# Graph attention layer: the gathers name 6252 rows of the table and 6251 of x, and one raw tile is gathered in two pieces

### What is the reference?

```
h = max(layernorm(x), 0)
h_src, h_dst = h @ W_src.T, h @ W_dst.T
e  = leaky_relu(e_src[src] + e_dst[dst]);  a  = softmax of e  over the edges of one dst
h_edge = X_edge @ W_edge.T
e2 = leaky_relu(e_edge + e_dst[dst]);      a2 = softmax of e2 over the edges of one dst
out = x + h_dst + segment_sum(a * h_src[src], dst) + segment_sum(a2 * h_edge, dst)
```

### What was edited?

Both gathers are given a source that names fewer rows: of the table the first 6252 of 6400, of x the first 6251 of 6272. All indices that are used lie below 6251. The last raw tile (the 24th) is gathered by two indirect DMAs, of 124 and of 4 rows; the indices of the 4 rows are loaded by a DMA of their own into partitions 0 to 3 of a small tile. VectorE's wait for the last four raw tiles counts five gathers.

```diff
+RAW_HELD = 124
...
+        idx_rest = sb("idx_rest", [P - RAW_HELD, 2], I32)
...
+        x_rows = nodes + 1 + nodes % 2
+        table_rows = nodes + (4 - nodes) % 8
...
+            c, k = divmod(RAW - 1, TILES)
+            sp.dma_start(idx_rest[:, :], src_t[RAW_HELD:P, c * TILES + k:c * TILES + k + 2]).then_inc(S["idx_rest_in"], 16)
             for k in range(2, len(x_parts)):
                 load_x(k)
...
             def raw_gather(r):
                 c, k = divmod(r, TILES)
-                g_.indirect_dma_start(out=rows[:, c, k, 0:P], out_offset=None, in_=x[:, :],
-                                      in_offset=bass.IndirectOffsetOnAxis(ap=idx[:, c, k:k + 1], axis=0)
+                held = RAW_HELD if r == RAW - 1 else P
+                g_.indirect_dma_start(out=rows[0:held, c, k, 0:P], out_offset=None, in_=x[0:x_rows, :],
+                                      in_offset=bass.IndirectOffsetOnAxis(ap=idx[0:held, c, k:k + 1], axis=0)
                                       ).then_inc(raw_sem[r // QUAD], 16)
+                if held < P:
+                    g_.wait_ge(S["idx_rest_in"], 16)
+                    g_.nop(nofuse=True)
+                    g_.indirect_dma_start(out=rows[held:P, c, k, 0:P], out_offset=None, in_=x[0:x_rows, :],
+                                          in_offset=bass.IndirectOffsetOnAxis(ap=idx_rest[:, 0:1], axis=0)
+                                          ).then_inc(raw_sem[r // QUAD], 16)
...
                     held = edges_in(c, t)
-                    g_.indirect_dma_start(out=rows[0:held, q, t, :], out_offset=None, in_=table[:, :],
+                    g_.indirect_dma_start(out=rows[0:held, q, t, :], out_offset=None, in_=table[0:table_rows, :],
...
                 if some[0] >= node_tiles:
-                    v.wait_ge(raw_sem[b - len(quad)], 16 * QUAD)
+                    v.wait_ge(raw_sem[b - len(quad)], 16 * (QUAD + (b == len(quads_all) - 1)))
```

More of the change, by code:

```diff
@@ L224, in gnn_program @@
             weights_ready rescale_ready diag_ready factors_ready wt_ready msg_ready
-            agg_done agg_out carried final_link half_result result_ready windows_out part_link part_ready quarter_ready
+            agg_done agg_out carried final_link half_result result_ready windows_out part_link part_ready idx_rest_in quarter_ready
             any_fill any_in any_ids any_fetched any_turned any_z any_zt any_spread any_logits any_below any_exps
```

### What did one profiled run look like?

One profiled execution on the slowest core, in us unless ns is written; L12 is line 12 of the kernel. 1 busy time (PEld: TensorE's weight loads), 2 busy tenths in 40 slices (PEclk: granted clock), 3 DMA queues, 4 the chain that ended last, 5 costly groups with the idle time before them and its releaser, 6 DMA issues.

```text
span 1014.4 us, 21888 instructions
## 1 busy us (share of the span) xinstructions
PE 894.2 (88%) x5608; PEld 748.5 (74%) x5608; DVE 796.4 (79%) x2177; ACT 347.5 (34%) x793; POOL 747.4 (74%) x797
## 2 busy tenths in 40 slices
PE   5889899999999988888998899889898988898897
PEld 4787777787877777766776777677677867776686
DVE  7787788888888777867787777777677867777886
ACT  6942233343323323322342333233322322332231
POOL 6777777777777777777777777777777777777770
PEclk9999999999999999999999999999989999999999
DMA  9769454454544444543454454345444544444430
GB/s 260 235 187 323 140 160 133 122 170 117 168 122 135 154 118 125 165 117 115 133 157 116 117 155 135 115 120 161 126 115 127 164 117 117 141 149 115 119 77 20
DMA packets 116188, 143.67 MB, mean 142 GB/s; under 512 B 39872, under 2 KB 97104, under 8 KB 109888
## 3 DMA queue, kind: packets, MB, share of 16 engines
q1 hardware_dynamic: 90704, 88.99, 27.6%
q0 software_dynamic: 25024, 54.35, 20.8%
q10 hardware_dynamic: 432, 0.00, 0.0%
HBM read 126.80 MB, written 16.46 MB: 141 GB/s over the span
## 4 chain that ended last, share of the span: by engine, by line
POOL 50%; issue 19%; PE 16%; DVE 9%; SPq 2%; DMA 1%; ACT 1%; POOLq 0%; DVEq 0%; ACTq 0%
POOL rows L560 48%; PE proj_ps L657 6%; PE agg_ps L708 6%; POOL rows L531 2%; PE turn_ps L645 1%; SPq L432 1%; SPq L431 1%; PE agg_ps L718 1%; DVE msg L1133 1%; DVE msg L1130 1%; DVE wt_ps L1214 1%; DVE run_max L1215 1%; PE agg_ps L628 1%; DVE wt_ps L1181 1%; DVE run_max L1182 1%
## 5 line engine op out<-in xcount | busy, mean ns | idle before, releaser
L560 POOL DMA_INDIRECT rows<-table,idx x758 | 717.7, 947 | 232.0 <-issue 229.8
L708 PE MATMUL agg_ps<-msg,hot_memory 128*128 128x264 f32 x1564 | 412.9, 404 | 0.6 <-DVE xn L1269 0.6
L708 PEld LDWEIGHTS agg_ps<-msg,hot_memory 128*128 128x128 f32 x1564 | 291.5, 199 | 43.7 <-DVE xn L1269 0.8
L657 PE MATMUL proj_ps<-w_edge_t,xe 128*128 128x132 f32 x1564 | 271.2, 310 | 0.2 <-ACT turned L853 0.2
L657 PEld LDWEIGHTS proj_ps<-w_edge_t,xe 128*128 128x128 f32 x1564 | 239.9, 191 | 12.8 <-ACT turned L853 0.5
L853 ACT ACTIVATE turned<-turn_ps 128x512 bf16<-128x512 f32 x196 | 116.7, 596 | 352.2 <-PE turn_ps L645 343.7
L865 ACT ACTIVATE he<-proj_ps 128x432 f32<-128x432 f32 (+1 forms) x293 | 138.6, 490 | 104.4 <-PE proj_ps L658 104.3
L658 PE MATMUL proj_ps<-window,turned 128*128 128x12 bf16 x782 | 133.7, 171 | 0.0
L645 PE MATMUL turn_ps<-ident,hot_memory 128*128 128x128 f32 x782 | 126.2, 285 | 0.0
L1041 DVE TENSOR_TENSOR hot_memory<-wt_ps,rel 128x1024 f32<-128x1024 f32 x98 | 118.9, 1215 | 0.1
L1133 DVE TENSOR_TENSOR msg<-he,wt_ps 128x1024 f32<-128x1024 f32 (+1 forms) x100 | 118.8, 1188 | 0.0
(11 more groups left out here) (137 smaller groups left out, 854.6 us busy)
## 6 DMA issues: line engine op xcount, KB each, us to landing
xe<-edge SPq DMA_DIRECT2D x49, 1024.0 KB
rows<-table,idx POOLq DMA_INDIRECT x758
runs<-dst_runs SPq DMA_DIRECT2D x49, 192.0 KB
base_rows<-base SPq DMA_DIRECT2D x98, 64.0 KB
out<-result SPq DMA_DIRECT2D x94, 64.0 KB
table<-hot_memory SPq DMA_DIRECT2D x12, 272.0 KB
base<-xn SPq DMA_DIRECT2D x3, 1024.0 KB, 10.6
out<-xn SPq DMA_DIRECT2D x3, 1024.0 KB
```

Source lines behind the costliest of these rows:

```text
L560: g_.indirect_dma_start(out=rows[0:held, q, t, :], out_offset=None, in_=table[:, :], in_offset=bass.IndirectOffsetOnAxis(ap=idx[0:held, id ...
L657: pe.matmul(proj_ps[n % 2][:, o:o + ROW], xe[:, q, t, :], w_edge_t[:, :], start=True, stop=True)
L708: pe.matmul(agg_ps[s][:, 0:G * GC], hot[:, q, t, :], msg[:, t, :, :].rearrange("p g k -> p (g k)"), start=(t == s * HALF), stop=False)
```

### What were the times without the change?

| | before |
|---|---|
| time, median of 3 runs | 1016.14 us (1015.44 to 1017.96) |
| profiled execution: time, span | 1016.27 us, 1014.4 us |
| TensorE busy | 894.2 us (88%) |
| VectorE busy | 796.4 us (79%) |
| GpSimd busy | 747.4 us (74%) |
| ScalarE busy | 347.5 us (34%) |
| DMA packets, hardware queue of SyncE | 90704, 27.6% of 16 engines' span |
| DMA packets, software queue of GpSimd | 25024, 20.8% of 16 engines' span |
| mean granted TensorE clock | 0.974 |

### What did the forecast say?

GpSimd's 758 table gathers were taken to set the pace after the first 40 us; 0.08 us less each gave 61 us, against 1.25 us for the extra gather and a microsecond or two for landing: 957 us, range 918 to 1035.

### What happened to the run time?

The edit hardly moved the run time (+0.19%).

The kernel became slower by a fifth of a per cent: 1018.91 us in the median of 20 runs against 1016.6 us before, a ratio of 1.0019 (95% interval 1.0011 to 1.0028). That is a loss of 2.3 us by the medians, and of 1.9 us (1.1 to 2.8) by the ratio. The profiled execution took 1017.73 us, with a span of 1015.8 us; before it was 1016.27 us and 1014.4 us.

A forecast was written before the change was run, and what follows sets the result against it.

The forecast's parts named there:

- The limit of 928 us: Table-gather stream: the most the change could gain was VectorE's 87.8 us of waiting for gathered rows, giving about 928 us.
- The step that failed: GpSimd's table gathers: a fixed part of some 0.85 us, if paid per share, shrinks by 0.08 us each, 61 us altogether.
- The rival: Table gathers: rows written one per share per step, so 24 more steps, 0.24 us each gather, about 1198 us; slower 0.28.
- The microsecond or two for later landing on fewer engines: Gathered rows: landing later because fewer engines carry each gather, a cost of a microsecond or two, paid once.
- The third case: Table gathers: fixed part paid whatever the layout, so the time stays at 1016 us; within 0.3% had chance 0.14.
- The extra raw gather: GpSimd's raw gathers at the start: one more gather from splitting the last raw tile adds 1.25 us, mostly in a lead.

### Why was the prediction wrong?

The forecast was 957 us, from 1016.1, with 58 chances in 100 of a faster kernel. It came out at 1018.9 us against 1016.6, 0.19% slower. That lies within the range of 918 to 1035; what was wrong is the direction, and a gain of 60 us that is not there. "Within 0.3%", which is what was measured, had been given 14 chances in 100.

**The main cause of the measured outcome is the split of the last raw tile.** With the split alone the kernel took 1018.8 us, 1.0019 of before, as the whole change did; with the shorter row counts alone it took 1.0001 of before; with four raw tiles split it took 1.0056. Gathering 124 rows and then 4 takes GpSimd 1.31 + 0.30 + 0.89 us instead of 0.94 us. Behind these gathers GpSimd normalises raw tiles that TensorE turns before it projects the last node tile, so the last table store and the first of the 758 table gathers come later: at 42.50 us for 41.30, and at 42.67 us with the split alone for 41.08 with the row counts alone. As the gathers follow one another at 1.25 us nearly to the end, whatever delays the first delays the last. The loss is 1.9 us by the ratio, between 1.1 and 2.8 us, and this delay of 1.2 to 1.6 us lies within it.

Whether anything else belongs to the loss is open. After the change TensorE stood 3.1 us and was then granted half its clock for about 3 us, early messages came later, and GpSimd waited 1.2 us for a buffer. But a wait as long stands in the trace of a kernel that named 6251 rows of the table and split nothing, in an execution of 1018.6 us where the median was 1016.8 us (0.9997 of before), and with four tiles split and half the clock for about 10 us there was none.

**Where the time was bounded: right.** The forecast said that GpSimd's gathers set the pace. A delay of 1.2 us at their start put the last gather 1.8 us later, and one of 6.4 us, with four tiles split, cost 5.7 us by the ratio. The limit of 928 us, from VectorE's 87.8 us of waiting for gathers, was not put to the test, as no gather became shorter.

**The step that failed: that the change alters how a gather is laid out, and that fewer shares cut the fixed part of its time.** The forecast held most of a gather's time to be fixed and paid once for each of the engines that share it, the number of which was to follow from a common divisor of the rows named and the 128 rows gathered. 0.08 us less for each of 758 gathers was to give 61 us; the 0.08 us was worked out from no row. The fixed part is indeed nearly all of a gather, but it does not hang on the rows that the source names: a table gather took 947 ns with 6400 rows named, 946 with 6252, and 947 with 6251. The layout did not change either, as far as the records show it. GpSimd's queue moved 25024 packets with 6400, 6252 or 6251 rows of the table and no tile split, and VectorE's first reduction of a chunk started 1.70, 1.70 and 1.69 us after GpSimd had issued the chunk's last gather. From the bare fact that 32 rows cost 0.88 us and 128 rows 0.94 us the forecast could conclude that a gather is mostly fixed cost; that named rows move this cost had no row behind it. The Trainium skill (DMA: Bandwidth & Descriptors, on the semaphore's 16) has engines chosen by a common divisor of both sides' sizes; no run here shows the rows named by an indirect gather's source taking part in that.

**The rival, that fewer shares mean more steps per gather and 1198 us,** rested on the same premise and fell with it. The microsecond or two for later landing on fewer engines is shown by no run: the time from a chunk's last gather to the reduction that waits for it was 1.70 us before and 1.73 us after. The third case, that the time stays at 1016 us if the fixed part is paid whatever the layout, was the true one for the row counts.

**The extra raw gather: near in its size, wrong in its place.** It was put at 1.25 us "mostly in a lead". GpSimd's rows give 1.56 us, as the gather of 124 rows is itself 0.37 us longer than one of 128. And GpSimd's share of the start has no lead: the normalising behind the raw gathers is waited for by TensorE (3.1 us) and, through the table, by GpSimd itself. It is the one term of the sum that the result shows.

### What carries over to other kernels?

Where one engine issues at a fixed pace to the end, look at what holds its first instruction: a microsecond there is a microsecond at the end, however small its share of the profile. Before a gain is multiplied by 758, look for a row in which the thing that is changed has moved the cost; here only the number of rows gathered had been seen to matter, and barely. And of a change with two parts, cost the small one on its own chain: it may be all that is left. Last, before a halt in a trace is put down to a change, look for it in a kernel without the change: here one as long stood in one that split nothing.

### What did the runs show of the hardware that was not expected?

- An indirect gather of 124 rows keeps GpSimd longer than one of 128: 1.28 to 1.31 us against 0.94, while 32 rows take 0.88 and 4 rows 0.89. Packets grew too, by 80 on GpSimd's queue for each tile split in two (25024, 25104, 25344 with none, one and four). Why is open.
- The same raw gathers, with the same row count, landed 3.3 us after issue in the kernel before and 5.6 us in the kernel with 6251 rows of the table, without a cost in time.
- The granted clock of TensorE, after the change, fell only when its idle 3.08 us were over: the first four turns after them, at 38.62 us, still took 0.63 us, the next, at 40.26 us, took 1.09. With four tiles split it stood idle for 8.42 us, the clock fell within them (0.84 from 36 to 38 us, 0.50 from 38 to 40), and already the first four turns took 1.09 us.
